# Two up chunks of the dense layer multiplied in the attention block ahead of it

### Which function is being tuned?

```python
# 16 batches of 256 rows, 512 features; layer 0 and then layer 1
x = x + attn(_ln(x) * (scale1 + 1.0) + shift1) * gamma1
h = _gelu_tanh((_ln(x) * (scale2 + 1.0) + shift2) @ Wfc1.T + bfc1)   # 512 -> 2048, the "up" product
x = x + (h @ Wfc2.T + bfc2) * gamma2                                  # 2048 -> 512, the "down" product
# layer 1: attention with rotary positions, then a gated MLP (silu(h @ Wg.T) * (h @ Wu.T)) @ Wd.T
```

### What does the change do?

Four PSUM banks are allocated once for all four blocks. At the end of the attention block TensorE multiplies up chunks 0 and 1 of the first dense block into two of them, when VectorE and ScalarE have taken what stood in these banks. The dense block begins with the gelus of both chunks in its steps 0 and 1; in step 2 follows that of chunk 2, in step 3 none, and from step 4 on all is as before, with the gelu one step behind its product. The weight pieces 3 to 15 are rounded in steps 1 to 7 and no longer in steps 0 to 5. The second attention and the second dense layer take their banks from the same four.

```diff
+    def hidden(self, pe, ps, b, j):
+        parts = self.up.parts("p (j k n) -> p j k n", j=self.NJ, k=CC)
+        if b.first():
+            self.weights.wait_for(pe, "up", j)
+        for k in range(CC):
+            if j == 0:
+                pe.wait_ge(self.hl_ready, b.count(CC, k + 1))
+            last = split_products(pe, ps[:, :], [w[:, j, k, :] for w in parts], (self.hh[:, k, :], self.hl[:, k, :]), k == 0, k == CC - 1)
+        last.then_inc(self.up_ready, 1)
...
-        psF = [pb(f"psF{i}", [P, C]) for i in range(4)]
+        psF = kept
...
                 opening()
                 over_batches(body, first=0)
+                pe.wait_ge(y_bias, B * TB)
+                pe.wait_ge(pT_ready[15 % G], B * NG)
+                pe.wait_ge(oTl_ready, B * NG)
+                for j in range(2):
+                    dense.hidden(pe, psF[2 + j], At(0, 0), j)
...
-        psT = [pb(f"psT{i}", [P, T]) for i in range(2)]
-        psU = [pb(f"psU{i}", [P, T]) for i in range(2)]
+        psT, psU = kept[0:2], kept[2:4]
...
-        PIECES_AT = {0: (3, 4, 5), 1: (6, 7), 2: (8, 9), 3: (10, 11), 4: (12, 13), 5: (14, 15)}
+        HIDDEN, GELU_AT = 2, {0: 0, 1: 1, 2: 2, 3: None}
+        PIECES_AT = {1: (3, 4), 2: (5,), 3: (6, 7), 4: (8, 9), 5: (10, 11), 6: (12, 13), 7: (14, 15)}
...
+        def gelu_chunk(b, s):
+            return (b, GELU_AT[s]) if b.first() and s in GELU_AT else chunk(b, s, ACT_LAG)
...
-                        bb, j = chunk(b, s, ACT_LAG)
-                        if bb.live(NB):
+                        bb, j = gelu_chunk(b, s)
+                        if bb.live(NB) and j is not None:
                             gelu(bb, j)
...
                 def up(b, j):
-                    if b.first():
-                        weights.wait_for(pe, "up", j)
                     wait(pe, act_ready, b.count(NJ, j - 1))
-                    for k in range(CC):
-                        if j == 0:
-                            pe.wait_ge(hl_ready, b.count(CC, k + 1))
-                        last = split_products(pe, psU[j % 2][:, :], [w[:, j, k, :] for w in W1],
-                                              (hh[:, k, :], hl[:, k, :]), k == 0, k == CC - 1)
-                    last.then_inc(up_ready, 1)
+                    dense.hidden(pe, psU[j % 2], b, j)
...
-                        if b.live(NB):
+                        if b.live(NB) and (b.value() > 0 or s >= HIDDEN):
                             up(b, s)
...
+        kept = [ctx.enter_context(nc.psum_tensor(f"kept{i}", [P, C], F32)) for i in range(4)]
...
-            attention_l0(nc, io, scratch, mods, dense)
+            attention_l0(nc, io, scratch, mods, dense, kept)
```

More of the change, by code:

```diff
@@ L193, in place @@
         self.hT_ready, self.h32_ready, self.hh_ready, self.hl_ready = sem("hT"), sem("h32"), sem("hh"), sem("hl")
+        self.up_ready = sem("up")
         order = [("up", 0, 1), ("up", 1, 2), ("up", 2, 4), ("down", 0, 1), ("down", 1, 2), ("up", 4, 6), ("down", 2, 4), ("up", 6, 8),
@@ L392, in rows, with attention_l0 @@
         return self.h32[:, two, of], self.hh[:, 0, two, of], self.hl[:, 0, two, of]
-def attention_l0(nc, io, scratch, mods, dense):
+def attention_l0(nc, io, scratch, mods, dense, kept):
     with ExitStack() as ctx:
@@ L1489, in over_blocks, with mlp_l0 @@
     over_batches(body, B // 2, first)
-def mlp_l0(nc, io, scratch, mods, dense, sem, attend):
+def mlp_l0(nc, io, scratch, mods, dense, sem, attend, kept):
     with ExitStack() as ctx:
@@ L1514, in mlp_l0 @@
         tiles["down"] = SplitTile(nc, ctx, "m0_down", NJ, C)
-        W1 = tiles["up"].parts("p (j k n) -> p j k n", j=NJ, k=CC)
         W2 = tiles["down"].parts("p (j n) -> p j n", j=NJ)
-        hh, hl, b1 = dense.hh, dense.hl, dense.small["b1"]
+        b1 = dense.small["b1"]
         xres = sb("xres", [P, 2, C])
@@ L1536, in mlp_l0 @@
         hT_ready, hl_ready = dense.hT_ready, dense.hl_ready
-        up_ready, act_ready, uh_ready, ul_ready, down_ready = sem("up"), sem("act"), sem("uh"), sem("ul"), sem("down")
+        up_ready = dense.up_ready
+        act_ready, uh_ready, ul_ready, down_ready = sem("act"), sem("uh"), sem("ul"), sem("down")
         y_bias, y_gamma, y_ready = sem("y_bias"), sem("y_gamma"), sem("y_ready")
@@ L1828, in _, with attention_l1 @@
                 over_blocks(body, 0)
-def attention_l1(nc, io, scratch, mods, attend, gated, base, sem):
+def attention_l1(nc, io, scratch, mods, attend, gated, base, sem, kept):
     with ExitStack() as ctx:
@@ L1871, in attention_l1 @@
         gated.place(nc, sem, io, base)
-        psF = [pb(f"psF{i}", [P, C]) for i in range(6)]
+        psF = [pb(f"psF{i}", [P, C]) for i in range(2)] + kept[2:4] + kept[0:2]
         psS = [pb(f"psS{i}", [P, TB, L]) for i in range(G)]
@@ L2424, in _, with mlp_l1 @@
                 over_batches(body, first=-1)
-def mlp_l1(nc, io, scratch, mods, gated):
+def mlp_l1(nc, io, scratch, mods, gated, kept):
     with ExitStack() as ctx:
@@ L2474, in mlp_l1 @@
         var, rstd = sb("var", [P, TT]), sb("rstd", [P, TT])
-        psT = [pb(f"psT{i}", [P, T]) for i in range(2)]
-        psG, psU = pb("psG", [P, T]), pb("psU", [P, T])
+        psT, psG, psU = kept[0:2], kept[2], kept[3]
         psD = [pb(f"psD{i}", [P, C]) for i in range(TT)]
@@ L2821, in two_layers @@
             dense.place(nc, sem, io, top)
-            attention_l0(nc, io, scratch, mods, dense)
+            attention_l0(nc, io, scratch, mods, dense, kept)
             sem1 = until_attention.enter_context(semaphores(nc, "a1"))
             attend.place(nc, sem1, io, top)
-            mlp_l0(nc, io, scratch, mods, dense, sem, attend)
+            mlp_l0(nc, io, scratch, mods, dense, sem, attend, kept)
             until_dense.close()
-            attention_l1(nc, io, scratch, mods, attend, gated, top, sem1)
-        mlp_l1(nc, io, scratch, mods, gated)
+            attention_l1(nc, io, scratch, mods, attend, gated, top, sem1, kept)
+        mlp_l1(nc, io, scratch, mods, gated, kept)
 def by_contraction(w):
```

### What did one profiled run look like?

One profiled execution on the slowest core, in us unless ns is written; L12 is line 12 of the kernel. 1 busy time (PEld: TensorE's weight loads), 2 busy tenths in 40 slices (PEclk: granted clock), 3 DMA queues, 4 the chain that ended last, 5 costly groups with the idle time before them and its releaser, 6 DMA issues. The chain is left out here.

```text
span 3032.9 us, 45443 instructions
## 1 busy us (share of the span) xinstructions
PE 2923.6 (96%) x16020; PEld 2352.1 (78%) x16020; DVE 1353.9 (45%) x3644; ACT 1311.8 (43%) x3273; POOL 884.5 (29%) x743
## 2 busy tenths in 40 slices
PE   6899999997999999999899999799999999999999
PEld 4677777775788888888677777588888888888887
DVE  5777777774322222222466666443233332222222
ACT  4787777774433333223366666532222232111111
POOL 3788888883011110111255545300000000000000
PEclk9999999997999999999899999999999999999999
DMA  3011111114211100111211212311111141111111
GB/s 143 26 50 50 50 50 50 37 46 154 101 49 49 49 18 32 49 49 39 87 45 50 64 63 72 132 58 70 56 56 56 56 156 53 63 49 42 42 42 42
DMA packets 90816, 185.39 MB, mean 61 GB/s; under 512 B 10272, under 2 KB 12960, under 8 KB 88160
## 3 DMA queue, kind: packets, MB, share of 16 engines
q1 hardware_dynamic: 83248, 170.58, 16.4%
q10 hardware_dynamic: 7344, 11.92, 1.2%
HBM read 131.01 MB, written 51.45 MB: 60 GB/s over the span
## 5 line engine op out<-in xcount | busy, mean ns | idle before, releaser
L97 PE MATMUL m_psU<-m_hh,m_up_high 128*128 128x512 f32 x1024 | 404.5, 395 | 12.9 <-PEq L54 6.4
L98 PE MATMUL m_psU<-m_hl,m_up_high 128*128 128x512 f32 x1024 | 400.0, 391 | 0.0
L99 PE MATMUL m_psU<-m_hh,m_up_low 128*128 128x512 f32 x1024 | 399.9, 391 | 0.0
L99 PE MATMUL m_psD<-m_down_high,m_ul 128*128 128x512 f32 x1024 | 398.5, 389 | 0.0
L97 PE MATMUL m_psD<-m_down_high,m_uh 128*128 128x512 f32 x1024 | 398.4, 389 | 0.0
L98 PE MATMUL m_psD<-m_down_low,m_uh 128*128 128x512 f32 x1024 | 398.4, 389 | 0.0
L2767 DVE TENSOR_TENSOR m_u<-m_psU,m_gate 128x512 f32<-128x512 f32 x128 | 88.5, 692 | 603.0 <-PE m_psU L99 601.8
L1673 ACT ACTIVATE m_act<-m_psU,m_b 128x512 f32<-128x512 f32 x128 | 88.1, 688 | 447.9 <-PE m_psU L99 447.9
L665 POOL TENSOR_TENSOR a_prob<-a_prob,a_rd 128x512 f32<-128x512 f32 x208 | 233.4, 1141 | 109.6 <-DVE a_rd L1288 108.6
L770 ACT ACTIVATE a_prob<-a_prob,a_nmax 128x256 f32<-128x256 f32 x512 | 253.3, 499 | 26.7 <-DVE a_nmax L1278 26.7
L1774 DVE TENSOR_TENSOR m_ul<-m_act,m_uh 128x512 fp32r<-128x512 f32 x128 | 100.7, 790 | 359.2 <-ACT m_uh L1676 359.2
(11 more groups left out here) (209 smaller groups left out, 5850.4 us busy)
## 6 DMA issues: line engine op xcount, KB each, us to landing
a_xin<-x SPq DMA_DIRECT2D x34, 512.0 KB, 4.7
a_xres<-x SPq DMA_DIRECT2D x64, 256.0 KB, 4.3
x<-a_y SPq DMA_DIRECT2D x64, 256.0 KB, 2.0
x<-m_y SPq DMA_DIRECT2D x64, 256.0 KB, 2.0
m_xres<-x SPq DMA_DIRECT2D x62, 256.0 KB, 5.3
m_xin<-x SPq DMA_DIRECT2D x60, 256.0 KB, 5.1
hidden<-m_h SPq DMA_DIRECT2D x8, 1024.0 KB, 5.0
x3h<-m_y SPq DMA_DIRECT2D x32, 256.0 KB, 2.2
```

Of the source, the lines that this page charges most:

```text
L97: eng.matmul(out, stat[0], mov[0], start=first, stop=False)
L98: eng.matmul(out, stat[0], mov[1], start=False, stop=False)
L99: return eng.matmul(out, stat[1], mov[0], start=False, stop=last)
```

### How fast was the old version?

| | |
|---|---|
| time, median of 3 runs | 3031.01 us (3029.83 to 3032.91) |
| the profiled execution's own time, and its span | 3035.14 us, 3032.9 us |
| TensorE's share of the span | 96% |
| VectorE, ScalarE, GpSimd | 45%, 43%, 29% |
| granted TensorE clock, mean of the span | 0.984 |
| 128x512 gelu of one chunk, mean | 688 ns |
| store of 256 KB, issue to landing, median | 2.0 us |

### What happened to the run time?

The kernel needs nearly the same time, 0.16% less.

The changed kernel takes 3026.35 us (median of 20 runs, 3019.73 to 3031.72) where the kernel before takes 3031.05 us (20 runs, 3024.20 to 3034.47). The ratio is 0.9984, with a 95% interval of 0.9977 to 0.9991: 4.7 us less, the interval being 2.7 to 7.0 us. Measured again beside each other the two had 3025.64 us (12 runs) and 3027.92 us (23 runs), ratio 0.9990 (0.9980 to 0.9999).

The account below looks back on a forecast made before the run. TensorE's path was taken to bound the kernel, the gain being how much earlier chunk 3 starts: 4.9 us, or 2.1 at a low clock, the second a little likelier. Predicted 3027.8 us, range 3024.6 to 3031.8.

Parts of the forecast that it names:

- What bounds the kernel there: At the change from attention to dense block: TensorE's path decides, never short of work once up chunk 3 has started.
- The products run slowly ahead of the barrier: End of attention block: the 24 moved products take 8.6 us, 743.7 to 752.3, the clock having already fallen.
- The barrier moves back: Start of the dense block: it begins near 753.9, 3.8 us late, and all weight loads with it.
- The hand-over: Between TensorE's last moved product and the new block: some 1.6 us remain of 4.0, about 2.0 being the store's landing.
- The start of chunk 2: Early dense block: ScalarE loads its table (1.28 us) and applies the gelu (0.7), so chunk 2 starts at 756.0.
- The second fall of the clock: Around chunk 2: 3.7 us of TensorE idling may leave the clock at 0.50 for another 6 us or so.
- two cases: Start of chunk 3: gain 4.9 us at full clock, or 2.1 if the clock stays low; the second a little likelier.
- What the gain was put down to: Change of blocks: 8.6 us of products removed from behind the barrier, 8.6 us added ahead of it, partly in idle time.
- The later rounding: Dense block weights: rounding down 0 and up 4 later has slack; up 4 is wanted near 766, rounded by 765.
- this way to a slower kernel: Dense block: late loads and rounding leave up 4 and the downs waiting at low clock, 3038 us; chance of slower 0.04.

### Why was the prediction right, and where it was not?

**The main cause.** Of the 4.7 us (2.7 to 7.0), 3.5 to 3.8 are seen at the change of blocks: from the last small product of the attention block to up chunk 4 of the dense layer TensorE takes 23.3 us where it took 27.0 (23.4 against 26.9 in a second pair of profiles). The larger part is the new order of rounding and not the moved products: the kernel before with nothing but the new order is 2.6 us faster there. The moved products bring another 1.2 us on top of it. Put in without the new order they brought 2.3 us, in an execution that happened to run them at full clock and so began the dense block 2.7 us sooner; at the low clock of the changed kernel's profiles they would by that have brought nothing (an estimate: 24.8 and 2.7 us, against 27.0 in the kernel before).

**What bounds the kernel there: right.** TensorE's chain was to decide, with no wait once chunk 3 has begun, and the dense layer behind the change is the same to 0.3 us in all profiles, so each microsecond by which chunk 4 starts sooner is kept.

**The products run slowly ahead of the barrier: right.** Expected were 8.6 us for the 24 products at a clock that had already fallen; it was about 8.4, from 742.92 to 751.36, with a product every 0.43 us up to 748.60. But this isn't certain in each execution: in the kernel with the moved products and the old rounding the clock was at 1.00 there and the block began 2.7 us sooner. The Trainium skill, page "TensorE: Matmul & The Clock Gate", section "What's actually happening", says that the same kernel meets a differing number of slow products from run to run. The traces agree that it varies (0.63 in one, 1.00 in the other, in the window from 745 to 750 us); why that one execution kept its clock no run here shows.

**The barrier moves back: right, slightly mis-sized.** The dense block was to begin 3.8 us later, and it was 3.54. The hand-over from TensorE's last product was put at 1.6 us, though the 4.0 us less the store's 2.0 that it was drawn from leave 2.0; measured were 1.3 us (751.36 to 752.70). This later beginning is the real price of the change: with chunk 0 alone moved, the stores and not TensorE close the block, at 7.7 us as before, and chunk 4 starts 20.4 us after the last small product, 2.9 us sooner than with both chunks moved (one profile, partly at a higher clock).

**The start of chunk 2: right.** 2.1 us after the block's beginning were expected for table load and gelu, 2.09 measured. The Trainium skill, page "ScalarE: Activation LUTs", section "What ACT_TABLE_LOAD costs", gives about 1.28 us for the load, as here, and a further 1.38 us of draining at each switch; here the gelu starts 1.29 us after the load did (754.05 less 752.76), on an engine that had been idle. In the kernel before, where the load came directly behind a rounding, it was 1.29 us too (758.36 to 759.65). So no draining is to be seen, and the measurement decides.

**The second fall of the clock: the mechanism right, the size off.** TensorE's idling before chunk 2 was either to cost nothing, with 4.9 us of gain, or to leave the clock low for some 6 us, with 2.1. The clock did fall, but for about 3.4 us, from 755.3 to 758.7; chunk 2 took 4.44 us, and the gain at chunk 3 was 3.67 us. The forecast gain of 3.2 us lay between two cases neither of which came, and that it was so near is in part luck. With nine useless products in the gap the clock stayed at 1.00, chunk 2 took 2.79 us, and chunk 4 came 1.44 us sooner.

**What the gain was put down to: wrong.** The prediction took 8.6 us of products out from behind the barrier and called that what is removed. It measured up to chunk 3 and so caught the right sum, but it didn't see that TensorE's 2.0 us of waiting for gelus in the kernel before had their own cause: ScalarE sat 3.27 us before the load of a piece wanted only for chunk 4, could round it no sooner than 7.4 us into the block (757.28 less 749.88), and had the gelu of chunk 0 behind it. That went with one line of the change. With the products moved and the old order kept, TensorE still waits 2.56 us for a gelu.

**The later rounding: right.** Loads and rounding that come later could have left TensorE waiting for the weights of chunk 4. They were ready at 763.0 (761.77 and 1.23) and wanted at 764.7, so this way to a slower kernel, at 3038 us, didn't open.

**The size of the total.** 3027.8 us was forecast, a gain of 3.2 us, and 3026.35 us measured, a gain of 4.7. About 1 us of it, beyond the 3.5 to 3.8 at the change of blocks, has no cause shown: two executions of one program differ by 3.15 us up to the end of the first attention alone, and measured a second time the gain was 2.3 us.

### What carries over to other kernels?

Work that is moved ahead of a barrier is free only up to the moment at which something else closes the block: move what fits into the idle time (here one chunk of two), and not more than that. Before moving anything, look at what an in-order engine stands in front of: a preparation that waits for a load, queued ahead of a result that TensorE needs, costs a stall that a change of order takes away. And read a change of a few microseconds at the place it touches, from one common event to the next, since the spans differ by more.

### What did the runs show of the hardware that was not expected?

The same program took 739.00 and 742.15 us to the same instruction in two executions, and the second attention took 535.96 to 543.62 us in eight profiles of six kernels (543.62 and 542.08 in two of one program), while the dense layer between them, where TensorE never waits, was within 0.3 us in all. The mean granted clock of the dense layer was 1.00 in the first profile of either kernel, that of the second attention 0.98, where TensorE has waits between its products. In the changed kernel the clock was still 1.00 while TensorE idled for 3.43 us and fell only after it had begun again (0.66 in the next 5 us). Products that write where nobody reads made the kernel locally faster, by 1.44 us for 2.3 us of added work, because they kept the clock at 1.00 over a gap of 3.4 us.
